# A causal attention and gated FFN block: where the first head's maxima start, where POOL splits the first FFN weights, and how FFN matmuls are spread over the steps

**Profiler page.** How to read it: one execution, slowest core, us unless ns; L and a number is a source line. 1 busy time by engine, 2 the same in 40 slices (tenths; PEclk the granted TensorE clock), 3 DMA queues, 4 the chain that set the end, 5 groups by cost and what they waited for, 6 DMA issues and landing times.

```text
span 1040.2 us, 18565 instructions
## 1 busy us (share of the span) xinstructions
PE 989.3 (95%) x6344; PEld 789.4 (76%) x6344; DVE 713.5 (69%) x1438; ACT 562.0 (54%) x1179; POOL 336.7 (32%) x587
## 2 busy tenths in 40 slices
PE   4997899999999998999979999999999999989997
PEld 3875777777777776788858877777878778768886
DVE  7684788888998876734473558888888888633433
ACT  3331577676777766732243326777677777733221
POOL 1996245555544431000000104434343443300000
PEclk9999899999999999999989989999999999989999
DMA  7996422323234203961137921232313222080111
GB/s 243 335 262 211 105 53 72 83 72 83 53 91 105 72 23 97 346 215 50 52 101 272 304 52 52 73 82 73 82 53 89 66 73 52 22 331 33 61 41 40
DMA packets 62349, 118.96 MB, mean 114 GB/s; under 512 B 6064, under 2 KB 23088, under 8 KB 62000
## 3 DMA queue, kind: packets, MB, share of 16 engines
q1 hardware_dynamic: 62256, 117.79, 36.9%
HBM read 75.56 MB, written 41.94 MB: 113 GB/s over the span
## 4 chain that ended last, share of the span: by engine, by line
PE 83%; POOL 7%; DMA 3%; DVE 3%; issue 2%; ACT 1%; SPq 1%; POOLq 0%; DVEq 0%; ACTq 0%
PE f L1198 32%; PE s L1163 8%; PE f L1066 7%; PE f L1068 7%; PE f L1067 7%; PE m L1147 4%; PE o L1179 3%; POOL wht_mid L514 3%; PE o L1181 3%; POOL wht_in L514 3%; PE xs L1147 2%; DMA qk_st<-m_lo 2%; PE m L1066 1%; PE m L1067 1%; PE m L1068 1%
## 5 line engine op out<-in xcount | busy, mean ns | idle before, releaser
L936 DVE TENSOR_TENSOR p_lo<-stage,p_hi 128x512 f16<-128x512 f32 (+2 forms) x288 | 190.5, 664 | 73.3 <-ACT p_hi L662 72.6
L652 ACT ACTIVATE stage<-s 128x512 f32<-128x512 f32 (+2 forms) x288 | 152.0, 528 | 149.5 <-PE s L1163 148.6
L1198 PE MATMUL f<-xt_hi,w_hi 128*128 128x512 f32 x512 | 204.4, 399 | 2.6 <-POOL w_lo L535 2.6
L1198 PE MATMUL f<-xt_lo,w_hi 128*128 128x512 f32 x512 | 204.2, 399 | 0.0
L1198 PE MATMUL f<-xt_hi,w_lo 128*128 128x512 f32 x512 | 204.1, 399 | 0.0
L1163 PE MATMUL s<-qk_st 98*128 98x512 f32 (+2 forms) x384 | 153.6, 400 | 10.8 <-DMA qk_st<-m_lo 8.2
L662 ACT ACTIVATE p_hi<-stage 128x512 f16<-128x512 f32 (+2 forms) x288 | 159.7, 554 | 0.0
L528 POOL TENSOR_SCALAR_AFFINE_SELECT stage<-stage 128x128 f32<-128x128 f32 x192 | 62.9, 328 | 266.3 <-ACT stage L652 266.2
L924 DVE CUSTOM_DVE_ANT_0 m<-m,causal 128x1024 f32<-128x1024 f32 (+3 forms) x128 | 131.3, 1026 | 16.2 <-PE m L1147 15.0
L535 POOL TENSOR_TENSOR w_lo<-w,w_hi 128x256 fp32r<-128x256 f32 x128 | 95.4, 762 | 67.3 <-ACT w_hi L680 47.1
L1198 PEld LDWEIGHTS f<-xt_hi,w_hi 128*128 128x128 f32 x512 | 98.0, 191 | 19.0 <-issue 2.9
(11 more groups left out here) (148 smaller groups left out, 1857.4 us busy)
## 6 DMA issues: line engine op xcount, KB each, us to landing
qk_st<-qk_stacks SPq DMA_DIRECT2D x96, 256.0 KB, 4.4
qk_stacks<-qk_hi SPq DMA_DIRECT2D x64, 256.0 KB, 3.2
w<-w1w SPq DMA_DIRECT2D x32, 512.0 KB, 3.5
qk_stacks<-qk_lo SPq DMA_DIRECT2D x32, 256.0 KB, 3.4
xb<-x SPq DMA_DIRECT2D x8, 512.0 KB, 6.6
wht_in<-w SPq DMA_DIRECT2D x4, 1024.0 KB, 7.8
w_butterflied<-wht_in SPq DMA_DIRECT2D x4, 1024.0 KB, 6.3
stage<-w_butterflied SPq DMA_DIRECT2D x16, 256.0 KB, 3.8
```

The lines of the kernel that those rows point to most:

```text
L652: act.activation(expd[q % NE][:, 0:end - need], SB[q % 2][:, 0, need - start:end - start], ACT.Exp).then_inc(exp_done, 1)
L936: dve.tensor_tensor(p_lo[q % NP][:, 0:end - need], expd[q % NE][:, 0:end - need], p_hi[q % NP][:, 0:end - need], ALU.subtract).then_inc(p_ ...
L1198: mm = pe.matmul(F[m][:, 0, :], w, v, start=k == 0, stop=k == GMM - 1)
```

**Starting point.**

- median of 3 runs: 1041.69 us (1039.0 to 1044.04)
- the profiled execution: 1041.96 us, span 1040.2 us
- TensorE busy: 989.3 us, 95%
- VectorE busy: 713.5 us, 69%
- ScalarE busy: 562.0 us, 54%
- POOL busy: 336.7 us, 32%
- mean granted TensorE clock: 0.981
- first batch: V projection, then heads: 68 to 93 us, then 105 to 404 us
- second batch: V projection, then heads: 589 to 613 us, then from 618 us

**Computes.**

```python
xn = layernorm(x)                                # x: 2 x 1024 x 512, float32
q, k, v = heads(xn @ Wq.T), heads(xn @ Wk.T), heads(xn @ Wv.T)   # 16 heads of 32
s = softmax(causal(q @ k.T / sqrt(32))) @ v @ Wo.T
h = silu(xn @ W1.T) * (xn @ W3.T)                # hidden width 2048
g = silu(fwht(h) @ W2.T)                         # Walsh-Hadamard transform along the hidden axis
out = x + s * g
```

**Change tried.**

`MAX_BEFORE` puts the blocks of the first head's maxima ahead of V groups 0 to 5 instead of 3 to 7, and the transposition of the maxima ahead of V group 7 (`MT_BEFORE`) instead of behind it; ScalarE and VectorE take their parts of it after V group 6. POOL transforms two slabs, splits the first FFN weights, and transforms the third slab then; ScalarE makes the high part of these weights after Q/K group 8 instead of 12. `ffn_upto` grants exactly four FFN matmuls a step up to the last head and spreads the rest over it; `FFN_PRE` is 8 instead of 9. One block of the maxima of each later head moves by one step (`MAX_AT`). The FFN matmuls ahead of the barrier wait for the residual of V group 5 instead of 4.

```diff
--- before.py
+++ after.py
@@ -51,8 +51,8 @@
 NE, NP = 4, 6
 SLOTS = NH * NS
 DRAIN = 6
-FFN_PRE = 9
-MAX_AT = [-4, -3, -1, 0, 1, 2, 4, 5]
+FFN_PRE = 8
+MAX_AT = [-4, -2, -1, 0, 1, 2, 4, 5]
 FIRST_MAX_AT = [0, 0, 1, 2, 3, 4, 5, 6]
 MT_AT = 7
 V_TOP = 1024.0
@@ -60,7 +60,8 @@
 COPY_AT = [7, 3]
 W13_AT = 2
 WV_AT = {9: (0, 1), 10: (2, 3)}
-MAX_BEFORE = {3: [0], 4: [1, 2], 5: [3, 4], 6: [5, 6], 7: [7]}
+MAX_BEFORE = {0: [0], 1: [1, 2], 2: [3, 4], 3: [5], 4: [6], 5: [7]}
+MT_BEFORE = 7
 NB = 4
 GROUPS = 4
 GMM = 3 * KT
@@ -70,12 +71,16 @@
 
 def ffn_upto(g):
 
-    return FFN_ALL if g >= SLOTS + 2 else FFN_PRE + (FFN_ALL - FFN_PRE) * (g + 1) // (SLOTS + 3)
+    even, last = SLOTS - NS, SLOTS + 2
+    if g < even:
+        return FFN_PRE + (g + 1) * GROUPS * GMM // NS
+    done = FFN_PRE + even * GROUPS * GMM // NS
+    return min(FFN_ALL, done + (FFN_ALL - done) * (g + 1 - even) // (last + 1 - even))
 
 
 def ffn_slot(i):
 
-    return next(g for g in range(SLOTS + DRAIN) if ffn_upto(g) > i)
+    return next(g for g in range(-1, SLOTS + DRAIN) if ffn_upto(g) > i)
 
 
 def build(nc, x, wq, wk, wv, wo, w1w3, w2, hadamard, out):
@@ -571,10 +576,12 @@
                 if b == 0:
                     pool.memset(ones_r[:].bitcast(F32), 1.0).then_inc(ones_ready, 1)
                     pool.wait_ge(xn_done, NT)
-                    for s in range(D // P - 1):
-                        transform_slab(s)
+                    transform_slab(0)
+                    transform_slab(1)
                 for piece in range(4):
                     w13_low(b * NH, piece)
+                if b == 0:
+                    transform_slab(2)
                 end_phase(pool, 3 * b + 1)
                 heads(b)
                 end_phase(pool, 3 * b + 2)
@@ -632,7 +639,7 @@
                     if g - 1 in WV_AT:
                         for kt in WV_AT[g - 1]:
                             split_wv(b, kt)
-                    if g == NQK - 4:
+                    if g == 2 * KT:
                         w13_high(b * NH)
                 if b == 0:
                     act.wait_ge(had_in, 16)
@@ -642,7 +649,8 @@
                     act.wait_ge(proj_ps, b * NG + g + 1)
                     act.activation(vparts[:, t, :, 0:DH], group_bank(g).rearrange("p (h d) -> p h d", h=NH),
                                    ACT.Copy).then_inc(proj_hi_done, 1)
-                maxima_hi(b * NH)
+                    if t == MT_BEFORE - 1:
+                        maxima_hi(b * NH)
 
             def exp(q):
                 c, k = STEPS[q % NS]
@@ -913,7 +921,8 @@
                     dve.wait_ge(proj_hi_done, b * NG + g + 1)
                     dve.tensor_tensor(vparts[:, t, :, DH:2 * DH], heads_of(group_bank(g)), vparts[:, t, :, 0:DH],
                                       ALU.subtract).then_inc(proj_lo_done, 1)
-                maxima_lo(b * NH)
+                    if t == MT_BEFORE - 1:
+                        maxima_lo(b * NH)
 
             def maxima(n, r):
 
@@ -1109,13 +1118,14 @@
                         pe.wait_ge(unscale_done, 1)
                         for r in MAX_BEFORE[g - NQK]:
                             maxima(b * NH, r)
+                    if g - NQK == MT_BEFORE:
+                        transpose_maxima(b * NH)
                     group(g)
                     if b == 0 and g == 2 * KT - 1:
                         bound_of_v()
                     if b == 0 and g == 3 * KT:
                         transpose_v_scale()
-                transpose_maxima(b * NH)
-                pe.wait_ge(proj_lo_done, (b + 1) * NG - NT // 2 + 1)
+                pe.wait_ge(proj_lo_done, (b + 1) * NG - NT // 2 + 2)
                 ffn(b * NH, 0, FFN_PRE)
 
             def bound_of_v():
```

**Forecast.** TensorE was taken to bound the heads. 3.0 us from the end of the first batch's V projection plus 2.8 from the clock made 5.8, less 0.3 for light last steps: 1036.2 us, range 1030.5 to 1042.5.

**Effect.** The edit hardly moved the run time (-0.42%).

The changed kernel takes 1036.39 us (median of 8 runs, 1034.92 to 1040.77), the kernel before 1041.13 us in its 8 runs (1039.0 to 1044.04). The ratio is 0.9958, with a 95% interval of 0.9939 to 0.9977: 4.4 us less, somewhere between 2.4 and 6.4 us (the two medians differ by 4.7 us).

A forecast was written before the change was run, and what follows sets the result against it.

The forecast's parts named there:

- The spread of the FFN matmuls: Heads: TensorE busy 99.73 of 100 us, moving FFN matmuls worth about nothing; 0.3 us off the gain for light last steps.
- The start of the V projection, first batch: VectorE, reaching its memset only at 69.71, lets TensorE restart near 71.6 us, 3.2 us late, after a 5 us gap.
- The low clock behind that wait: First batch's V projection: a low clock after the new gap at its start costs about 2.5 us.
- The end of the V projection, first batch: TensorE itself comes last, POOL's third slab hides; scores start near 102.4 instead of 105.40 us, 3.0 us earlier.
- The second batch: Late V projection start costs about 1.4 us; scores stay near 618.4, gap before them shrinks from 2.56 to about 1.6.
- The clock behind the barriers: Around the first scores: shorter gaps may keep the clock up, about 2.8 us per batch; half counted, 2.8 in all.
- The strongest way to slower: Heads: four matmuls a step delay scores 0.03 us each, 12 us over 384 steps, about 1048 us; chance 0.08.

**Why the prediction was right, and where its steps were off.**

The change made the kernel 4.4 us faster (ratio 0.9958, 0.9939 to 0.9977), where 5.5 us were forecast. That is a change within 0.5%, which had been given a chance of 0.42. The main cause is POOL's order: with the first head's FFN split moved ahead of the third W2 slab, and nothing else, the kernel took 1034.93 us, ratio 0.9937, and the first scores of the first batch started at 97.56 instead of 105.40 us. Before, the SP queue held the load of the next FFN weights, which waits for that split, and a 1 MB slab load ahead of the store of the maxima; with the split early, the store of the low maxima was issued at 95.12 instead of 99.87 us, and TensorE's wait of 2.57 us for the split went too. The spread of the FFN matmuls gives another 2.2 us alone (0.9979, 0.9969 to 0.9989). The early maxima take some of both away: with them undone, the changed kernel took 1033.24 us (0.9917, 0.9898 to 0.9936) instead of 1036.39. The prediction had counted POOL's order and the early maxima as one gain of 3.0 us at the first scores, with a late start charged inside it, and did not see that POOL's order alone brings more than the whole change.

Point by point:

- **The start of the V projection, first batch (the step that failed).** The prediction let VectorE release TensorE at 71.6 us, after a gap of 5 us and 3.2 us late. TensorE waited 6.9 us, to 74.76, and its first V matmul was 7.4 us late (1.0 us of it because the Q/K groups had ended later). The releaser was another one: the load of the first head's stacks, which stood behind a 1 MB slab load. The prediction did not ask when the stacks land in their new place; in the kernel before they landed at 73.75 us by the trace, well ahead of their first use at 76.64, but behind the forecast 71.6. With the slab load moved behind the stacks, VectorE did release TensorE, at 71.17, after 4.6 us, and the kernel took 1033.36 us. So VectorE was the second limit, rightly placed, behind a first that was not looked for. In "DMA: Bandwidth & Descriptors", section Queues, rings and completion order, the Trainium skill says that the transfers which one engine issues share one row of rings, and that each DMA engine consumes descriptors in ring order. The trace agrees: with the slab ahead, the maxima that need the stacks started at 74.76 us, with the slab behind, at 71.17.
- **The low clock behind that wait.** The prediction charged 2.5 us. The granted clock did fall (0.51 from 71 to 78 us), but half of that stretch passed in the wait itself: seven wide matmuls start between 74.76 and 77.89 us and take 3.1 us, where seven at 0.23 us take 1.6. The term was about a microsecond too large here. How long the stretch lasts was not the same each time: behind the wait of 4.6 us in the kernel with the slab load moved, some 13 matmuls follow each other by 0.43 us, which is about the 2.5 us charged.
- **The end of the V projection, first batch.** That TensorE comes last there and hides POOL's third slab was right: the barrier was released by TensorE's queue at 102.7 us, and POOL's slab had ended at 94.8. The scores started at 103.98; 102.4 was forecast, 1.6 us too early because of the late start, so that this term gave 1.4 us instead of 3.0. The kernel with the early maxima alone had its scores at 104.71, with the late split still in place: the early maxima leave POOL's order hardly anything to gain there, as both remove the same wait.
- **The second batch.** The wait for the last residual was forecast as 1.4 us and measured as 1.41. From the first Q/K matmul to the first scores the batch took 77.06 us, 77.03 before: no change, as forecast. The gap ahead of these scores shrank from 2.56 to 1.31 us, 1.6 forecast.
- **The clock behind the barriers.** A full gain was put at 2.8 us for each batch (13 matmuls at 0.20 us are 2.6), and half of it was counted, 2.8 us in all. The clock stayed up in both batches (1.00 from 104 to 110 and from 614 to 622 us, where the eight microseconds from 617 to 625 had 0.57 before), and the first heads took 20.62 and 19.66 us instead of 21.89 and 21.54: 3.2 us, with 0.5 us of it from a shorter wait ahead of the second head and against two more FFN matmuls in each of them. So the clock stayed up each time, at somewhat more than half of the full price; in the kernel before the low stretch behind the first scores had lasted 6.3 us in the second batch, but only 4.1 us in the first. In the table of the Trainium skill's "TensorE: Matmul & The Clock Gate" (Part 1) the engine has just two speeds, 1.2 GHz when idle and 2.4 GHz when busy. The trace agrees: wide matmuls follow each other by 0.43 us in the low stretch at 76 us and by 0.23 us from 78 us on.
- **The spread of the FFN matmuls (mis-sized, with the wrong sign).** The sum takes 0.3 us off the gain for it (1041.7 less 5.8, plus 0.3, is 1036.2), since TensorE is busy for 99.73 of 100 us in the heads. It measured 2.2 us of gain alone. In the second batch of that kernel the first fifteen heads carry 20 matmuls more (720 instead of 700) and took 3.5 us more in sum, where 20 at 0.23 us are 4.6; the last head and the drain carry 19 fewer and lost 4.4 us, their full price. In the first batch the balance was larger. So a TensorE that is busy nearly all of the time in the timeline still had some room between its matmuls, and an even pace found part of it; which instructions gave it was not isolated.
- **The strongest way to slower** (0.03 us more per step, 12 us) did not come: the heads became longer by less than the matmuls added to them would cost, and the last head gave it back.

That the total came out near the forecast is luck in part, as the misses had opposite signs. Between the two profiled executions the end of the V projection gave 1.6 us less than forecast and the tail of the first batch took 1.3 us more; the clock gave 0.4 us more, and the spread, by its medians, 2.5 us more (pieces from single executions and from medians, which do not add up exactly).

What stays open: the tail of the first batch, which no part of the change touches, took 39.0 us in the kernel before from the first transposition of the context to the first down matmul, 40.3 in the changed kernel and 39.8 to 42.0 in the others. Each is one profiled execution, and no run isolated it. Nor is it known why the Q/K groups of the first batch end anywhere from 66.3 to 68.1 us.

**What to carry to other kernels.**

When work is moved earlier, list every input that its first instruction waits for and ask of each when it lands in the new place: here VectorE's residual and scale were found, and the stacks, of which the kernel before had the last only at 73.75 us, were not. A store that the next phase waits for should not stand in a queue behind loads that wait for something else. And of two changes that remove the same wait, only one is paid for: here POOL's order brought 6.6 us alone, and with the spread only 3.6 us on top of the early maxima. Starting the maxima two V groups later kept the early transposition, avoided the wait, and took the kernel to 1027.65 us.

**What the hardware showed that was not expected.**

An issue on the SP queue took longer right behind large loads. In the kernel before, the issue of the high maxima right behind a 0.5 MB and a 1 MB load took 3.52 us; with POOL's order alone, with no load just ahead, it took 0.76. With the slab load moved behind the stacks, a 256 KB store's issue behind the slab load took 6.97 us, and the first stack load's issue fell from 2.00 us (right behind the slab load) to 0.33 us. The low maxima, 4 KB, were therefore not only late in landing but late in being issued. How an issue's time depends on what is in flight was not measured further.
